# Two rounds of message passing: second edge pass begun inside the last node steps, edge norms and beginning in another order

### What is the reference?

```python
# x: 100000 x 128, src/dst: 25000 edges sorted by dst, edge_attr: 25000 x 128
h  = relu(layernorm(x))                                        # round 1
m  = relu(concat(h[src], h[dst], edge_attr) @ msg_W1 + msg_b1) @ msg_W2 + msg_b2
u  = relu(concat(h, segment_sum(m, dst)) @ upd_W1 + upd_b1) @ upd_W2 + upd_b2
x  = x + layernorm(h + u) * gamma + beta
h  = relu(layernorm(x))                                        # round 2
m  = relu(concat(h[src], edge_attr) @ W1a + b1a) @ W1b + b1b
agg = segment_sum(m, dst) / max(count, 1)
x  = x + relu(concat(h, agg, u0) @ W2a + b2a) @ W2b + b2b
```

### Which lines change?

The last edge group is summed, normalised and stored a step earlier; the second pass' first pieces stand inside the last steps (`TAIL` is 98) with narrower waits in place of `first_phase_done`, and its buffers are laid so that those still in use aren't touched. In even steps TensorE does the edge transposes behind the d product, and ScalarE norms the source rows before hT and the destination rows behind uT. In the beginning x is loaded first, the list work stands later on VectorE, and the reciprocal of the counts is moved to step 96.

```diff
@@ sync
+            load_x(0)
             sp.dma_start(dstc[:, :, :], dst_cols).then_inc(lists_in, 16)
             sp.dma_start(srcc[:, :, :], src_cols).then_inc(lists_in, 16)
-            load_x(0)
...
+                if s == TAIL + 2:
+                    store_x1_edge(LAST)
+                    sp.wait_ge(L["rcount_out"], 16)
+                    sp.wait_ge(N["xn"], NP)
+                    sp.wait_ge(N["zb"], NP)
+                    sp.wait_ge(A["xdn"], EG)
+                    sp.wait_ge(A["m_ps"], EG)
+                    for i in range(B_FIRST, 1):
+                        second_loads(i)
@@ tensor
-                e = k
-                if even and edge(e):
-                    pe.wait_ge(A["xsn"], e + 1)
...
-                    transposes(psU[:, 0:GROUP], a_xsn, TILES)
-                    pe.wait_ge(A["xdn"], e + 1)
-                    transposes(psU[:, GROUP:PAIR], a_xdn[e % 2], TILES).then_inc(A["sd_ps"], 1)
...
                     rows_product(psD, [n_uT[p % 2]], upd_W2s, 0, PAIR_TILES).then_inc(N["d_ps"], 1)
+                e = k
+                if even and edge(e):
+                    pe.wait_ge(A["xsn"], e + 1)
...
+                    transposes(psU[:, 0:GROUP], a_xsn, TILES)
+                    pe.wait_ge(A["xdn"], e + 1)
+                    transposes(psU[:, GROUP:PAIR], a_xdn[e % 2], TILES).then_inc(A["sd_ps"], 1)
...
+                    if s == TAIL - 1:
+                        rows_product(psT, [a_uT], upd_W2s, 0, TILES).then_inc(A["o_ps"], 1)
...
-            first_phase_done(pe)
+                if s == TAIL + 1:
+                    pe.wait_ge(N["h1T"], NP)
+                    second(-1)
             pe.wait_ge(second_w_in, 32)
+            pe.wait_ge(N["v1T"], NP)
+            pe.wait_ge(N["v0T"], NP)
+            pe.wait_ge(N["out"], NP)
+            for i in range(0, B_END):
+                second(i)
@@ scalar
                 e = k
+                if even and edge(e):
...
+                    norm(2 * e - 1, XS, TILES, a_xsn, a_xs[e % 2]).then_inc(A["xsn"], 1)
...
-                e = k
-                if even and edge(e):
...
-                    norm(2 * e - 1, XS, TILES, a_xsn, a_xs[e % 2]).then_inc(A["xsn"], 1)
...
-                    norm(2 * e - 1, XD, TILES, a_xdn[e % 2], a_xd[e % 4]).then_inc(A["xdn"], 1)
                 p = s + 1
                 if pair(p):
                     act.wait_ge(N["u_ps"], p + 1)
                     if pair(p - 2):
                         act.wait_ge(N["d_ps"], p - 2 + 1)
                     relu(n_uT[p % 2][:, :], psU[:, :], col(UPD_B1)).then_inc(N["uT"], 1)
+                e = k
+                if even and edge(e):
+                    if edge(e - 2):
+                        act.wait_ge(A["t"], e - 2 + 1)
+                    norm(2 * e - 1, XD, TILES, a_xdn[e % 2], a_xd[e % 4]).then_inc(A["xdn"], 1)
@@ vector
-                dve.reciprocal(rcount, count3).then_inc(L["rcount"], 1)
...
+                if s == TAIL + 1:
+                    edge_affine(LAST)
...
-                if s == -2:
-                    lists_first()
                 if s == -1:
                     lists_second()
...
                     invert(an, s % 2, S["link"], s + 3).then_inc(S["norms"], 1)
+                if s == -2:
+                    lists_first()
...
-                if s == -1:
+                if s == TAIL + 2:
+                    second(-2)
+                    second(-1)
+                if s == 0:
                     lists_third()
-                if s == 0:
+                if s == 1:
                     bias_split()
...
+                if s == NP - 2:
+                    dve.wait_ge(L["rcount"], 1)
+                    dve.reciprocal(rcount, rcount).then_inc(L["rcount"], 1)
@@ gpsimd
-            first_phase_done(pool)
-            pool.wait_ge(free_in, 16)
+            all_landed(pool, n_x1_stored, NP)
+            all_landed(pool, a_stored, EG)
+            pool.wait_ge(N["xn"], NP)
+            pool.wait_ge(A["xdn"], EG)
```

More of the change, by code:

```diff
@@ L243, in _ @@
                     sp.dma_start(same_d, samer).then_inc(L["same_out"], 16)
-                if s == 0:
[L245 to L253, removed]
+                if s == 2:
                     sp.wait_ge(bias_chain, 5)
@@ L271, in _ @@
                 if s % 2 == 0 and edge(e):
-                    if edge(e - 1):
+                    if e == 0:
+                        sp.wait_ge(L["same_out"], 16)
+                    else:
                         sp.wait_ge(A["sum"], e - 1 + 1)
                     sp.dma_start(a_same[:, :], list_row(same_d, e)).then_inc(a_same_in, 16)
+                if s == 1:
+                    sp.wait_ge(W["dve"], 8)
+                    for r in range(6):
+                        sp.dma_start(msg_upd_rows[r:r + 1, :], msg_upd_parts[:, r % 3, :]).then_inc(W["rows_in"], 16)
+                    sp.wait_ge(L["count"], 3)
+                    sp.dma_start(counts_d[0], counts_hi).then_inc(L["counts_out"], 16)
+                    sp.dma_start(counts_d[1], counts_lo).then_inc(L["counts_out"], 16)
+                    sp.wait_ge(L["counts_out"], 32)
+                if s % 2 == 0 and edge(e) and e > 0 or s == 1:
                     if edge(e - 1):
@@ L292, in _ @@
                 e = k - 3
[L293 to L318, removed]
+                if s % 2 == 0 and edge(e) and e < LAST - 1:
+                    store_x1_edge(e)
+            for i in range(1, B_END):
+                second_loads(i)
             all_landed(sp, b_scattered, EG, TILES)
@@ L477, in _, with second @@
             ta_ps, tb_ps, z_ps, d_ps = psT[:, 0:GROUP], psT[:, GROUP:PAIR], psU[:, 0:GROUP], psU[:, GROUP:PAIR]
             m_ps, u_ps = (psV_lo, psV_hi), (psD[:, 0:GROUP], psD[:, GROUP:PAIR])
[L479 to L481 removed]
+            def second(i):
                 g = i
@@ L514, in _ @@
                     rows_product(d_ps, [b_uT[0][r], b_uT[1][r]], W2bs, 0, TILES).then_inc(B["o_ps"], 1)
+            pe.wait_ge(ident_ready, 2)
+            for s in range(FIRST, END):
+                k = s // 2
+                even = s % 2 == 0
+                p = s + 1
+                if pair(p):
+                    pe.wait_ge(N["xn"], p + 1)
+                    if pair(p - 4):
+                        pe.wait_ge(N["h1T"], p - 4 + 1)
+                    transposes(psT, n_xn[p % 2], PAIR_TILES).then_inc(N["hT_ps"], 1)
+                e = k - 1
+                if even and edge(e) and e < LAST:
+                    pe.wait_ge(A["uT"], e + 1)
+                    if pair(s - 3):
+                        pe.wait_ge(N["v1T"], s - 3 + 1)
+                    rows_product(psV, [a_uT], upd_W2s, 0, TILES).then_inc(A["o_ps"], 1)
+                e = k
+                if not even and edge(e):
+                    pe.wait_ge(A["sdT"], e + 1)
+                    pe.wait_ge(a_attr_in[e % 2], landed(e, 2))
+                    if pair(s - 3):
+                        pe.wait_ge(N["v1T"], s - 3 + 1)
+                    if e == 0:
+                        pe.wait_ge(L["count"], 1)
+                    product(psV_lo, msg_W1s, 0, [(0, a_sdT[:, 0:GROUP]), (1, a_sdT[:, GROUP:PAIR]), (2, a_attrT[e % 2][:, :])]
+                            ).then_inc(A["m_ps"], 1)
+                p = s - 3
+                if pair(p):
+                    if p == 0:
+                        pe.wait_ge(bias_rows_in, 48)
+                    pe.wait_ge(N["v0T"], p + 1)
+                    pe.wait_ge(N["v1T"], p + 1)
+                    if pair(p + 3):
+                        pe.wait_ge(N["t"], p + 3 + 1)
+                    else:
+                        pe.wait_ge(N["out"], p - 1 + 1)
+                    for half_ in range(2):
+                        biased_rows_product(psD, [n_v0T[p % 2], n_v1T[p % 2]], W2bs, TILES * half_).then_inc(N["o_ps"], 1)
+                p = s + 1
+                if pair(p):
+                    pe.wait_ge(N["hT"], p + 1)
+                    if pair(p - 4):
+                        pe.wait_ge(N["v0T"], p - 4 + 1)
+                    if p == 0:
+                        pe.wait_ge(node_w_in, 32)
+                    pair_product(psU, upd_W1s, 0, 0, n_hT[p % 2]).then_inc(N["u_ps"], 1)
+                if s == -1:
+                    fold_first()
+                p = s - 2
+                if pair(p):
+                    pe.wait_ge(N["x1n"], p + 1)
+                    if pair(p + 3):
+                        pe.wait_ge(N["hT"], p + 3 + 1)
+                    if s == TAIL:
+                        pe.wait_ge(A["t"], EG)
+                    transposes(psT, n_x1n[p % 2], PAIR_TILES).then_inc(N["h1T_ps"], 1)
+                e = k
+                if not even and edge(e):
+                    if e == 0:
+                        pe.wait_ge(W["dve"], 3)
+                        pe.wait_ge(W["rows_in"], 96)
+                    pe.wait_ge(A["sum"], e + 1)
+                    pe.wait_ge(a_counts_in, landed(e, 1, 2))
+                    pe.matmul(psV_hi, msg_upd_rows[:, :], a_counts[:, :], start=True, stop=False)
```

(256 more changed lines are left out.)

297 lines of the change are left out of this document (65 added, 232 removed).

### What does the profiler show before the change?

How to read it: one execution, slowest core, us unless ns; L and a number is a source line. 1 busy time by engine, 2 the same in 40 slices (tenths; PEclk the granted TensorE clock), 3 DMA queues, 4 the chain that set the end, 5 groups by cost and what they waited for, 6 DMA issues and landing times.

```text
span 2338.3 us, 38040 instructions
## 1 busy us (share of the span) xinstructions
PE 2209.0 (94%) x11138; PEld 1446.2 (62%) x11138; DVE 1950.4 (83%) x7314; ACT 1607.0 (69%) x3092; POOL 1877.9 (80%) x1527
## 2 busy tenths in 40 slices
PE   3899999999999999999999999999968999999997
PEld 2566666666666666666666666666644555555554
DVE  7899999999999999999999999999847677677663
ACT  3688888888888888888888888888833433334332
POOL 5788888888888888888888888888627888888876
PEclk8999999999999999999999999999989999999999
DMA  5546555564655556465555646555444444444441
GB/s 147 142 135 175 165 157 159 163 182 142 175 164 157 159 164 183 140 175 163 157 159 163 183 139 176 163 158 150 126 132 125 140 132 132 134 140 132 133 132 55
DMA packets 185564, 351.16 MB, mean 150 GB/s; under 512 B 37833, under 2 KB 90839, under 8 KB 185358
## 3 DMA queue, kind: packets, MB, share of 16 engines
q1 hardware_dynamic: 131150, 245.61, 31.2%
q0 software_dynamic: 51744, 101.48, 19.9%
q10 hardware_dynamic: 2464, 1.64, 0.2%
HBM read 220.91 MB, written 129.25 MB: 150 GB/s over the span
## 4 chain that ended last, share of the span: by engine, by line
PE 81%; POOL 9%; issue 5%; DVE 2%; ACT 1%; DMA 1%; POOLq 0%; SPq 0%; ACTq 0%; DVEq 0%
PE psD L353 17%; PE psU L331 16%; PE psV L331 16%; PE psT L326 8%; PE psD L344 8%; POOL out L931 4%; POOL room L927 4%; PE psD L331 3%; PE psD L350 3%; PE psU L326 2%; PE psV L451 2%; PE psU L344 2%; PE psV L452 2%; PE psV L344 2%; PE psV L450 1%
## 5 line engine op out<-in xcount | busy, mean ns | idle before, releaser
L531 ACT ACTIVATE room<-room,an_shift,an_rstd 128x128 f32<-128x128 f32 x1568 | 623.1, 483 | 10.1 <-DVE an_shift L691 7.0
L672 DVE BATCH_NORM_STATS2 an_stats<-room 128x6 f32<-128x128 f32 x2352 | 481.4, 277 | 9.3 <-DMA room<-x 5.9
L353 PE MATMUL psD<-W2bs,room 128*128 128x128 f32 x3136 | 402.1, 281 | 0.0
L353 PEld LDWEIGHTS psD<-W2bs,room 128*128 128x128 f32 x3136 | 364.8, 191 | 44.4 <-issue 44.4
L931 POOL DMA_INDIRECT row_map_scratch<-edge_row,rowidx x196 | 294.2, 1501 | 59.7 <-issue 59.7
L326 PEld LDWEIGHTS psT<-ident,room 128*128 128x128 f32 x1960 | 230.4, 142 | 172.0 <-issue 163.4
L927 POOL DMA_INDIRECT src_row<-row_map_scratch,srcc x196 | 286.4, 1461 | 59.7 <-issue 59.7
L326 PE MATMUL psT<-ident,room 128*128 128x128 f32 x1960 | 256.3, 274 | 45.7 <-ACT room L531 25.1
L941 POOL TENSOR_TENSOR room<-room,free_b 128x1024 f32<-128x1024 f32 x98 | 232.2, 2369 | 38.1 <-DVE room L707 23.0
L521 ACT ACTIVATE room<-psT 128x1024 f32<-128x1024 f32 (+1 forms) x294 | 251.3, 873 | 11.2 <-PE psT L326 11.2
L927 POOL DMA_INDIRECT room<-x_scratch,src_row x196 | 197.0, 1005 | 75.8 <-issue 57.0
(11 more groups left out here) (118 smaller groups left out, 3943.9 us busy)
## 6 DMA issues: line engine op xcount, KB each, us to landing
room<-x SPq DMA_DIRECT2D x98, 512.0 KB
room<-x POOLq DMA_DIRECT2D x98, 512.0 KB, 6.3
x_scratch<-room SPq DMA_DIRECT2D x98, 512.0 KB, 3.4
out<-room SPq DMA_DIRECT2D x98, 512.0 KB, 4.2
a_room<-edge_attr_T SPq DMA_DIRECT2D x49, 256.0 KB, 3.5
a_same<-same_scratch SPq DMA_DIRECT2D x49, 256.0 KB, 3.2
x_scratch<-a_room SPq DMA_DIRECT2D x49, 256.0 KB, 4.6
room<-x_scratch SPq DMA_DIRECT2D x49, 256.0 KB, 3.0
```

The costliest lines, as they stand in the source:

```text
L353: last = pe.matmul(tile(ps, j), tile(part, j), weights[:, h, :], start=False, stop=(h == len(parts) - 1 and j == first + TILES - 1))
L531: last = act.activation(tile(dst, j), tile(src, j), func, bias=an.shift[r][:, c:c + 1], scale=an.rstd[r][:, c:c + 1])
L672: last = dve.bn_stats(norms.stats[b % 2][:, first + j, :], tile(src, j))
```

### How fast was the old version?

| | |
|---|---|
| time, median of 3 | 2338.21 us (2336.64 to 2338.73) |
| profiled execution | 2340.09 us, its span 2338.3 us |
| busy | PE 2209.0 (94%), DVE 1950.4 (83%), POOL 1877.9 (80%), ACT 1607.0 (69%) |
| 200 to 1700 us | PE 1467.0, DVE 1383.1, POOL 1262.8, ACT 1244.2 of 1500; granted clock 1.00 |
| 1740 to 1760 us | PE 1.9 of 20; granted clock 0.52 |
| 1900 to 2290 us | PE 387.6, POOL 313.3, DVE 262.3, ACT 150.3 of 390 |
| 300 to 1700 us, PE idle before the edge transposes into psU | 30.8 us in 41 waits |

### What did the forecast say?

The prediction took TensorE to run the first phase without a gap except 0.75 us every two steps. 2338 + 26 (pairs) - 19.5 (transition) - 9 (beginning) = 2335.5, leaned to 2334 us, between 2315 and 2348.

### Did it help?

The kernel now needs 0.54% more time.

The changed kernel takes 2350.08 us (median of 6 runs, 2348.18 to 2350.85) against 2337.18 us of the kernel before (6 runs, 2336.21 to 2338.73). The ratio is 1.0054 with a 95% interval of 1.0041 to 1.0067: slower, by 12.9 us.

A forecast was written before the change was run, and what follows sets the result against it.

The forecast's parts named there:

- That one gap closes and a larger one opens: TensorE, first phase: the 0.75 us gap before the edge transposes shrinks, a larger one opens behind late node norms.
- The size of the loss in a pair: First phase: edge transposes 1.4 us later against 0.93 slack; some 0.55 us in each of about 47 pairs, 26 us lost.
- Leaning from the sum, 2335.5, to 2334: Final forecast set below the sum because the loss in the steps hangs on half microseconds ScalarE might make up.
- The beginning: Start: u product of the second node group, at 42.6 behind list work, comes about 10 us earlier; 9 counted.
- The transition: Second pass: last gathers land near 1730 instead of 1752.1, second message product starts near 1751 instead of 1770.5; 19.5 us won.
- The strongest way to the other side: Not faster: the v1 relu stalls TensorE fully and the beginning gives only 5 us; about 2345 us.
- The chances: Whole kernel: 0.45 faster by over 0.2%, 0.27 within it, 0.28 slower.

### Why was the prediction wrong?

I forecast 2334 us (2315 to 2348) from three terms: 26 us lost in the pairs of steps, 19.5 won in the transition, 9 won in the beginning. The kernel took 2350.08 us, 12.9 more than before.

The main cause: in even steps the edge transposes were put behind the d product (the node update's second product into psD; the u product is its first, into psU). ScalarE does their relu and then, in order, the eight node norms that TensorE needs at the beginning of the odd step. These norms used to end 0.93 us before TensorE began on them; now TensorE stands ready some 0.9 us before it can begin. A pair of steps takes 34.95 us instead of 34.09, which is 39.5 us over 46 pairs, and the rest of the kernel wins less than that: 31.4 us in the two profiled executions, 26.6 by the medians. With the old order of transposes and norms put back alone, the changed kernel took 2314.68 us instead of 2350.08; with the new order alone put into the kernel before, it took 2374.39 instead of 2336.03. With the eight norms of the odd step made one activation (which leaves out part of the computation) the changed kernel took 2308.18 us, and the kernel before, where they are in time, 2335.72 against 2337.24.

- **That one gap closes and a larger one opens** was right. The gap before the edge transposes (0.75 us) went, one of 0.33 came before the d product and one of 0.75 before the transposes of the odd step.
- **The size of the loss in a pair was the step that failed.** I put 0.45 us on the late norms and 0.15 on the relu of the v1 product behind them, took 0.55 of that sum, and got 26 us; measured it is 0.86 us a pair, 39.5 us in all. From start to start, the stretch from the u product to the transposes of the odd step grew by 0.57 (9.63 to 10.20), that from there to the message product by 0.21 (0.88 to 1.09), and that to the next product by 0.08 (2.67 to 2.75). The 0.57 can be taken apart. The edge relu came 1.44 us later and not 1.37, since the d product took 1.88 us behind its gap where I had 1.79. And I counted the slack to the end of the norms, 0.93, while TensorE takes another 0.06 to start (norms end at 709.51, transposes start at 709.57): 1.44 + 0.06 - 0.93 = 0.57. Behind it I had 0.15 and it is 0.29. The v1 relu ends at 710.51 and the message product starts at 710.66, and its first four matmuls then take 1.79 us instead of 1.72; how the 0.29 divides between the relu and the slower start was not tested.
- **Leaning from the sum, 2335.5, to 2334** because ScalarE might make up the loss had nothing under it. Between the edge relu and the node norms ScalarE has no idle time, and its idle time ahead of them (0.57 us) is a wait for TensorE's edge transposes.
- **The beginning** was expected to give 9 us and gave 10.75 in the profiled execution, 7.6 in that of the changed kernel with the old edge order. The first norms on ScalarE start at 8.29 us instead of 16.34. The x rows come earlier (first statistics at 4.88 instead of 7.42), and the list work on VectorE, which stood between the first variances and their reciprocal at 15.73, now stands behind. The change also loads the square root's table at 2.23 us, while nothing waits for it, instead of at 9.88; it takes 1.28 us in both traces. In the kernel before that load was hidden behind the list work (the root was through at 11.50), so it counts only now that the list work is gone; no run tested it alone. The Trainium skill ("ScalarE: Activation LUTs", What ACT_TABLE_LOAD costs) states about 1283 ns for the load itself; this case's trace agrees.
- **The transition** was expected to give 19.5 us and gave 17.89 in the profiled executions, and another 2.75 in the second pass. Counted from the u product of step 96, the last of the first gathers landed 46.9 us later instead of 68.0. But the old transition took 83.40 and 82.79 us instead of 86.36 in two other traces that have it, and the new one 69.66 to 70.41 instead of 68.47 in four others, so its usual worth is 12 to 14 us. What I had not counted is the reciprocal of the counts, 3.33 us on VectorE, which was moved from the beginning to step 96: the d product of that step waited 2.35 us for VectorE instead of 0.33 for ScalarE, some 2 us by this wait.
- **By the medians** this second miss counts too. I had 28.5 us for beginning and transition together; with only these in place the kernel won 21.3 us (2314.68 against 2336.03), and their addition to the new edge order won 24.3 (2374.39 to 2350.08).
- **The strongest way to the other side**, the v1 relu stalling TensorE fully and a gain of only 5 us in the beginning, gave 2345. The first happened in part; the second did not.

The time lies 2 us above the range. The chances went astray with the sizes: three terms that nearly cancel left a sum close to zero, and the largest of them was the least exact.

### What carries over to other kernels?

Moving a short task behind another on the bounding engine also delays what a second engine makes of it. Before such a move, measure the slack of that engine's next product, here 0.93 us, against the delay, here 1.4 us; the delay that is over comes back as a gap in every step. When many steps repeat, a small error in one weighs much: the 0.31 us a pair that the forecast lacked are 14 us over 46 pairs, more than the new beginning won. Price each new gap from start to start, with the hand-over and the slower start behind it. And time the parts of a bundled change apart: here the new beginning and transition won 21 us and the new edge order lost 35.

### What did the runs show of the hardware that was not expected?

The d product is slower behind a wait: from its start to that of the edge transposes behind it it takes 1.88 us behind a gap of 0.33 (702.46 to 704.34) and 1.89 behind one of 1.07 (719.58 to 721.47, in the changed kernel with all eight edge norms back in front of the relu of the u product), and 1.78 to its successor without one (704.17 to 705.95 in that same kernel). The edge transposes lose less: 0.90 us behind a gap of 0.75 (732.98 to 733.88 in the kernel before), 0.88 without one (704.34 to 705.22 in the changed kernel). Why was not tested. The gaps of the timeline are also smaller than what they cost: the one of 0.75 us before the odd step's transposes stands in a start-to-start time of 2.63 us for the v0 product (706.94 to 709.57), which takes 1.72 with no gap behind it, so 0.91 us.

The overlapped transition also kept the clock. In the kernel before, TensorE ran almost nothing between 1740 and 1760 us, and its granted clock was 0.52 there, close to the lower of its two levels (1.2 of 2.4 GHz), and 0.89 in the 20 us after; the first message product, at 1760.27, took 5.62 us. The stretch (length, then busy time of PE, PEld, DVE, ACT and POOL, granted clock, DMA share, GB/s):

```profile
1740.00:1760.00 20.00, 1.94 (x8) 1.57 (x9) 7.24 (x29) 0.90 (x2) 13.66 (x14) 0.52 0.55 167
```

In the kernel after the clock stays through the transition, and the same product takes 3.69 us:

```profile
1740.00:1760.00 20.00, 15.36 (x94) 11.24 (x95) 9.10 (x35) 12.07 (x23) 9.73 (x10) 1.00 0.78 248
1760.00:1780.00 20.00, 14.60 (x63) 8.20 (x62) 15.08 (x61) 5.06 (x8) 16.42 (x17) 1.00 0.39 116
```

So 1.9 us of what the transition won between these two executions came with the clock. How much varies: in two other traces with the old transition this product took 4.64 and 4.26 us. In the changed kernel with the old edge order the clock did fall, to 0.83 between 1720 and 1740 us, where TensorE had waited 2.32 and 0.41 us for VectorE, and one of the last node products took 3.71 us instead of 1.98.
